# One of two small sends per group moved from SyncE's queue to ScalarE's in an eight-core language-model block

## The chip, the cores and the metric

The kernel runs on the 8 cores of one Trainium2 chip. Each core computes four of the 32 sequences by itself; the cores exchange nothing. The metric is the device time in microseconds of the slowest core. Engines are named as in the profile: PE (TensorE; PEld is its weight load), ACT (ScalarE), DVE (VectorE), POOL (GpSimd), SP (SyncE). A name with a q behind it (SPq, ACTq) is the engine's instruction queue, which also issues DMAs.

## The reference

Token ids of shape 32 x 512 are looked up in three tables (of width 256, 64 and 16, each multiplied by its own matrix to width 256); then comes one attention block with 16 heads of width 16, rotary positions and a causal softmax, and one gated feed-forward block, each behind a layer norm and with a residual sum:

```python
h = tok_ref(x, t0, t1, t2, w0, w1, w2)
h = h + attn_ref(layernorm(h), wq, bq, wk, bk, wv, bv, wp, bp)
h = h + ffn_ref(layernorm(h), W_r, W_k, W_v, mu_r, mu_k)
# attn: att = softmax(where(causal, rope(q) @ rope(k).T / 4, -inf)); y = att @ v
# ffn:  r = sigmoid(xr @ W_r); k = relu(xk @ W_k)**2; r * (k @ W_v)
```

The softmax subtracts each row's maximum, as usual. All values are float32.

## The kernel before

A core works through four batches (b = 0 to 3, one sequence of 512 tokens each) and, in each, through four groups of four heads; groups are counted through, G = 0 to 15. What each engine does, and in which order, is written out by hand in the table `ORDER` (lines 63 to 140): one string per engine, of units such as `T.5` (unit T of group 5). An engine executes its string strictly in order, and semaphores order the engines among each other.

For a group the units are:

- M0 to M5 (PE, line 434): scores of queries by keys into PSUM; DVE takes the row maxima out of them (L859, L855) into `rowmax`.
- T (PE, line 475): two transposes turn the maxima of the group into a 16 x 128 tile in PSUM. ACT copies it, rounded to the type fp32r, into the high part of `maxT` (L665, semaphore `max_hi_done`); DVE subtracts that from the PSUM tile and writes the low part (L867), which also gives the PSUM slot free.
- mh and ml (SP, line 359): two DMAs of 8 KB each send the high and the low part from `maxT` into rows 62 and 63 of each half of `qs`, the stack of queries. The rows of `ks` that stand against them hold -1. Both count on the semaphore `max_in`, and the first U of the group waits until both have landed.
- U0 to U5 (PE, line 451): scores again, of keys by queries, now with the maximum subtracted inside the product; ACT takes the exp of each (L653) from PSUM into `probs`. D0 to D3 (POOL, L1010) mask the diagonal blocks, V0 to V3 (PE, L465) multiply with the values into `ps_pv`.
- y (ACT, L660) copies `ps_pv` out; SP sends it on in five DMAs (unit yo, L373 and L376); rc, ro and rb (DVE, then SP, L381 and L387) form the inverse sums of the softmax and spread them by way of DRAM. POOL multiplies them in (L812).

PE's results other than V go through four PSUM slots: A, B and C of two banks, L of one. Each unit names its slot, and PE can't start it before the slot's last unit has been read out by ACT or DVE.

The units of different groups and batches are interleaved: behind T.5 on ACT, say, come the exps of group 4. The embedding, the q, k, v products, the projection and the feed-forward block of neighbouring batches fill the places between. On SP mh and ml stand behind each other in every group; between them and the next pair come the stack copies (sh, sl, L319: up to six DMAs of 128 KB), the y sends and the normalisers. Two early sets of stack copies (th, tl) are issued by ACT's queue.

Of the kernel before, what the change touches and what calls it, by code (L numbers as in the profile page):

```python
# [9 lines left out]
F32, F32R, BF16, I32, U32 = (mybir.dt.float32, mybir.dt.float32r, mybir.dt.bfloat16, mybir.dt.int32,  # L10
                             mybir.dt.uint32)
# [5 lines left out]
P = 128  # L17
NCORES = 8
B_ALL, T, C, H = 32, 512, 256, 16
# [8 lines left out]
E0, E1, E2 = 256, 64, 16  # L28
# [4 lines left out]
R64 = P // 2  # L33
KQK = 62
# [27 lines left out]

ORDER = {
# [6 lines left out]
    ),  # L70
# [28 lines left out]
    ),  # L99
    "act": (  # L100
# [13 lines left out]
    ),  # L114
    "dve": (
# [55 lines left out]
def tower(nc, ids, table, w_tok, w_qkv, b_qk, w_p, b_v, b_p, w_r, w_k, w_v, mu, cos_sin, consts, out):  # L171
    with ExitStack() as ctx:
        def sb(name, shape, dt=F32):
            return ctx.enter_context(nc.sbuf_tensor(name, shape, dt))

        def sem(name):
            return ctx.enter_context(nc.semaphore(name))
# [31 lines left out]
        qs = sb("qs", [P, HP, T], F32R)  # L209
# [5 lines left out]
        maxT = sb("maxT", [HG * TB, 2, 2, P], F32R)  # L215
        y_raw = sb("y_raw", [P, T])
        y = sb("y", [P, KC, T])
# [8 lines left out]
        h1 = (sb("h1", [P, TB, C]), xn)  # L226
# [8 lines left out]
        neg = h1[0][0:2].rearrange("p t c -> p (t c)")[:, 0:T]  # L235
# [9 lines left out]
        consts_set, emb_set, neg_set, stack_set, neg_in, warm_set, cast_done = (  # L245
            sem(x) for x in ("consts_set", "emb_set", "neg_set", "stack_set", "neg_in", "warm_set", "cast_done"))
# [15 lines left out]
        max_done, max_hi_done = sem("max_done"), sem("max_hi_done")  # L262
        max_in = [sem(f"max_in{g}") for g in range(NG)]
# [23 lines left out]
        def read_out(step, key):  # L287

            unit = (step, key)
            return emptied[SLOT[unit]], TURN[unit] + 1  # L290

        def own(b):

            return int(b == B - 1)

        def turn(b):

            return 0 if b == B - 1 else b
# [24 lines left out]
        def sync_part(sp, item, key):  # L323
            b = G = key
            g = G % NG
            if item == "loadqkv":
                sp.dma_start(stage, w_qkv.rearrange("(k p) c -> p k c", p=P)).then_inc(qkv_in, 16)
                sp.dma_start(bqk[:], b_qk).then_inc(qkv_in, 16)
            elif item == "loadrope":

                sp.wait_ge(gathered[TB - 1], 16)
                sp.dma_start(rope[:], cos_sin).then_inc(rope_in, 16)
                sp.dma_start(cst[:, TB, :], consts[:, 1, :]).then_inc(tri_in, 16)
            elif item == "loadrest":

                sp.wait_ge(gathered[TB - 1], 16)
                for to, of in ((wp, w_p), (wr, w_r), (wk, w_k), (wv, w_v)):
                    sp.dma_start(to, of.rearrange("(k p) c -> p k c", p=P)).then_inc(rest_in, 16)
                for to, of in ((bvcol[:], b_v), (bprow, b_p), (muc[:], mu)):
                    sp.dma_start(to, of).then_inc(rest_in, 16)  # L340
            elif item == "neg":

                sp.wait_ge(neg_set, 1)
                sp.wait_ge(stack_set, 2)
                for e in range(2):
                    sp.dma_start(ks[R64 * e + KQK:R64 * e + R64, :, :].bitcast(F32), neg.unsqueeze(1).to_broadcast([2, HP, T])).then_inc(neg_in, 16)
            elif item[:2] in ("sh", "sl"):

                stack_copies(sp, int(item[2]), int(item[1] == "l"), b, (0, 1) if b > 0 else (0,))
            elif item in ("mh", "ml"):  # L350

                j = int(item == "ml")
                if j == 0:
                    sp.wait_ge(max_hi_done, G + 1)
                else:
                    sp.wait_ge(*read_out("T", G))
                if G == 0:
                    sp.wait_ge(stack_set, 2)
                sp.dma_start(qs[KQK + j:P:R64, 2 * g:2 * g + 2, :].bitcast(F32), maxT[:, g % 2, j, :].bitcast(F32)
                             ).then_inc(max_in[g], 16)  # L360
            elif item in ("out0", "out1"):
                u = int(item[3])
                sp.wait_ge(fin_done[own(b)][u], turn(b) + 1)
                sp.dma_start(out[b][:, 2 * u:2 * u + 2, :], gate[own(b)][:, 2 * u:2 * u + 2, :]).then_inc(stored, 16)
            elif item == "yo":

                c = g // 2
                sp.wait_ge(y_out, G + 1)
                if G >= NG:

                    sp.wait_ge(hi_done[0]["y"], KC * (G // NG - 1) + c + 1)
                    sp.wait_ge(y_lo_done[c], G // NG)
                sp.dma_start(sums[:, g, :], y_raw[D:P:32, :]).then_inc(y_in[g], 16)  # L373
                for hd in range(HG):
                    row = 64 * (g % 2) + D * hd
                    sp.dma_start(y[row:row + D, c, :], y_raw[32 * hd:32 * hd + D, :]).then_inc(y_in[g], 16)  # L376
            elif item == "ro":
                sp.wait_ge(sums_done, G + 1)
                if G >= NG:
                    sp.wait_ge(inv_in[g], 16 * (G // NG))  # L380
                sp.dma_start(inv_dram[g].rearrange("h (q t) -> (h q) t", t=HG * T // P), inv_sums[:, g, :]).then_inc(inv_out[g], 16)  # L381
            elif item == "rb":
                c = g // 2
                sp.wait_ge(inv_out[g], 16 * (G // NG + 1))
                if G >= NG:
                    sp.wait_ge(y_norm, KC * (G // NG - 1) + c + 1)
                sp.dma_start(inv_rows[64 * (g % 2):64 * (g % 2) + 64, c, :],  # L387
                             inv_dram[g].unsqueeze(1).to_broadcast([HG, D, T])).then_inc(inv_in[g], 16)
# [247 lines left out]
        def scalar_part(act, item, key):  # L636
            b = G = key
            g = G % NG
# [22 lines left out]
            elif item == "T":  # L661
                act.wait_ge(filled, place("T", G))
                if G >= 2:
                    act.wait_ge(max_in[(g - 2) % NG], 32 * ((G - 2) // NG + 1))
                act.activation(maxT[:, g % 2, 0, :].rearrange("p (e t) -> p e t", e=2), ps[SLOT[item, key]][0:HG * TB, :, 0:R64], ACT.Copy  # L665
                               ).then_inc(max_hi_done, 1)
            elif item[0] == "E":
                tb = int(item[1])
                act.wait_ge(filled, place(item, b))
# [437 lines left out]
```

## Time and profile before

| | us |
|---|---|
| three runs, median (lowest, highest) | 294.48 (289.66, 294.52) |
| the profiled execution | 294.4 |
| span of its slowest core (core 6) | 292.7 |
| spans of its eight cores | 281.8 to 292.7 |

The span runs from the first to the last instruction of a core. The profiled execution's rows are those of core 6 unless a row says otherwise. A group of instructions is given with its line in the kernel, its engine and operation, what it writes and reads, its count and its busy time; "idle before" is the time in which the engine stood still ahead of it, with what ended it. In a timeline the columns are start in us, length in us, engine, line, operation, tiles and count, and in brackets the idle time before. Neighbouring pieces of one kind are merged into one row (x2), whose length then covers both.

### The profile page before, as it was taken

The numbers are of one execution on the slowest core, as the hardware profiler recorded it, in microseconds if no ns is written. First come the engines' busy times: TensorE is split into PE (matmuls) and PEld (weight loads), VectorE is DVE, ScalarE is ACT, GpSimd is POOL, SyncE is SP. The second block draws the span as 40 slices with busy tenths as digits, with TensorE's granted clock in tenths as the row PEclk, the third lists the DMA queues.
The fourth block names the chain that finished last, engine by engine and source line by source line (L and its number), as shares of the span: only waits on it lengthen the run. The fifth ranks groups of instructions, "written<-read, shape, count | busy, mean of one in ns | idle before, by whom it ended". The sixth has DMA issues, their size and how long they took to land.

```text
span 292.7 us, 6065 instructions; the slowest of 8 cores (281.8 to 292.7 us)
## 1 busy us (share of the span) xinstructions
PE 266.8 (91%) x2068; PEld 175.3 (60%) x2068; DVE 218.3 (75%) x546; ACT 167.3 (57%) x262; POOL 169.2 (58%) x211
## 2 busy tenths in 40 slices
PE   8888749999999999999999999999999998978992
PEld 3466527875645445555766767576447665447892
DVE  6033238599988989688989885998995896676955
ACT  1136041251478837377667967726897867753870
POOL 4347403686456856535776655777783766746521
PEclk9999575999999996899999999999999999999999
DMA  5999961412401634411421252174133112000004
GB/s 129 124 94 179 105 82 43 140 38 91 143 6 52 203 68 114 155 28 48 142 82 22 67 177 56 46 174 132 31 122 118 42 51 74 3 1 2 0 2 143
DMA packets 19668, 24.35 MB, mean 83 GB/s; under 512 B 6853, under 2 KB 11030, under 8 KB 19638
## 3 DMA queue, kind: packets, MB, share of 16 engines
q1 hardware_dynamic: 17910, 19.64, 23.8%
q0 software_dynamic: 768, 2.75, 9.1%
q10 hardware_dynamic: 960, 1.57, 1.6%
q8 instruction: 17, 0.28, 0.4%
q14 instruction: 13, 0.11, 0.1%
HBM read 7.17 MB, written 2.20 MB: 32 GB/s over the span
## 4 chain that ended last, share of the span: by engine, by line
PE 50%; DVE 16%; DMA 13%; POOL 7%; issue 6%; ACT 3%; SPq 2%; ACTq 0%; DVEq 0%; POOLq 0%
DMA emb<-in_table,row_id 8%; PE ps_pv L465 8%; PE ps_L L575 3%; PE ps_L L520 3%; DVE ps_C L859 3%; PE ps_A L498 3%; PE ps_C L498 3%; DVE ps_B L859 3%; DMA inv_dram<-inv_sums 2%; PE ps_L L533 2%; PE ps_B L451 2%; PE ps_C L434 2%; ACT probs L653 2%; DVE ps_A L859 2%; PE ps_A L451 2%
## 5 line engine op out<-in xcount | busy, mean ns | idle before, releaser
L1010 POOL TENSOR_SCALAR_AFFINE_SELECT probs<-probs 128x512 f32<-128x512 f32 x64 | 41.4, 656 | 43.4 <-ACT probs L653 36.8
L465 PE MATMUL ps_pv<-probs,vx 128*17 128x128 f32 (+3 forms) x512 | 44.7, 449 | 0.7 <-POOL probs L1010 0.5
L859 DVE CUSTOM_DVE_ANT_0 ps_C<-ps_C,cst 128x512 f32<-128x512 f32 (+1 forms) x52 | 31.5, 646 | 4.2 <-PE ps_C L434 4.0
L653 ACT ACTIVATE probs<-ps_A 128x1024 f32<-128x1024 f32 (+2 forms) x34 | 30.1, 884 | 7.8 <-PE ps_A L451 7.6
L653 ACT ACTIVATE probs<-ps_B 128x1024 f32<-128x1024 f32 (+2 forms) x33 | 29.3, 887 | 7.2 <-PE ps_B L451 6.4
L653 ACT ACTIVATE probs<-ps_C 128x1024 f32<-128x1024 f32 (+2 forms) x29 | 25.3, 871 | 10.9 <-PE ps_C L451 7.6
L859 DVE CUSTOM_DVE_ANT_0 ps_B<-ps_B,cst 128x512 f32<-128x512 f32 (+1 forms) x44 | 27.5, 664 | 4.2 <-PE ps_B L434 4.2
L1018 POOL DMA_INDIRECT emb<-in_table,row_id x16 | 16.3, 1019 | 14.6 <-PE ps_B L486 7.6
L465 PEld LDWEIGHTS ps_pv<-probs,vx 128*17 128x17 f32 x512 | 10.2, 97 | 18.6 <-issue 8.6
L859 DVE CUSTOM_DVE_ANT_0 ps_A<-ps_A,cst 128x384 f32<-128x384 f32 (+1 forms) x32 | 18.9, 632 | 2.5 <-PE ps_A L434 2.3
L1048 POOL TENSOR_TENSOR hb<-h,bias_p 128x512 f32<-128x512 f32 x8 | 10.3, 1294 | 17.3 <-DVE bias_p L905 12.0
L840 DVE BATCH_NORM_STATS2 ln_stats<-h 128x6 f32<-128x256 f32 x28 | 10.4, 413 | 12.9 <-ACT h L680 12.8
L859 DVE DVE_READ_ACCUMULATOR2_ANT rowmax<- 128x1 f32 x128 | 17.7, 138 | 0.0
L931 DVE SCALAR_TENSOR_TENSOR rot<-ps_L,bqk,rope 128x512 f32<-128x512 f32 x20 | 14.1, 744 | 4.3 <-PE ps_L L520 2.9
L434 PE MATMUL ps_C<-ks,qs 62*128 62x128 f32 (+3 forms) x92 | 15.9, 377 | 0.3 <-DVE rowmax L859 0.3
L451 PE MATMUL ps_A<-qs,ks 64*128 64x256 f32 (+3 forms) x94 | 14.8, 356 | 1.2 <-DVE rowmax L859 0.6
L790 POOL TENSOR_TENSOR qk_lo<-rot,qk_hi 128x1024 fp32r<-128x1024 f32 x6 | 14.3, 2382 | 2.7 <-ACT qk_hi L702 2.7
L434 PE MATMUL ps_B<-ks,qs 62*128 62x512 f32 (+3 forms) x80 | 13.8, 379 | 1.1 <-ACT embT L672 0.4
L451 PE MATMUL ps_B<-qs,ks 64*128 64x384 f32 (+3 forms) x84 | 14.2, 370 | 0.4 <-ACT probs L653 0.2
L855 DVE TENSOR_REDUCE rowmax<-ps_A 128x4 f32<-128x1024 f32 (+1 forms) x13 | 12.7, 974 | 1.4 <-PE ps_A L434 1.4
L830 POOL TENSOR_TENSOR mix_lo<-mix_k,mix_hi 128x512 fp32r<-128x512 f32 x7 | 9.4, 1340 | 7.5 <-ACT mix_hi L727 7.4
L594 PE MATMUL ps_pv<-warm 128*128 128x512 bf16 x50 | 13.5, 380 | 0.0
(356 smaller groups left out, 717.2 us busy)
## 6 DMA issues: line engine op xcount, KB each, us to landing
qs<-qk_hi SPq DMA_DIRECT2D x28, 128.0 KB, 2.6
ks<-qk_hi SPq DMA_DIRECT2D x28, 128.0 KB, 2.6
ks<-qk_lo SPq DMA_DIRECT2D x14, 128.0 KB, 2.6
qs<-qk_lo SPq DMA_DIRECT2D x14, 128.0 KB, 2.8
y<-y_raw SPq DMA_DIRECT2D x48, 32.0 KB
inv_rows<-inv_dram SPq DMA_DIRECT2D x12, 128.0 KB
out_h<-gate SPq DMA_DIRECT2D x6, 256.0 KB, 2.2
probs<-in_w_qkv SPq DMA_DIRECT2D x1, 768.0 KB, 6.0
```

Of the source, the lines that this page charges most:

```text
L434: mm = pe.matmul(tiles[e][:, j, :], qs[R64 * e:R64 * e + KQK, hp, P * tb:P * tb + P], ks[R64 * e:R64 * e + KQK, hp, 0:width], start=not se ...
L451: mm = pe.matmul(bank(item, key, e)[:, width * j:width * j + width], ks[rows, hp, P * sbk:P * sbk + P], qs[rows, hp, P * sbk:T], start=(j ...
L465: mm = pe.matmul(ps_pv[32 * hd:32 * hd + D + 1, P * sbk:T], vx[par][:, sbk, HG * g + hd, :], probs[sbk][:, hd % 2, hd // 2, :], start=(sbk ...
L498: mm = pe.matmul(bank(item, key)[:, C * j:C * j + C], embT[0:n, tb, c, :], wtok[0:n, c, :], start=(c == 0), stop=(c == EC - 1))
L594: pe.matmul(ps_pv[:].rearrange("p (k t) -> p k t", t=P), warm[:], warm[:].unsqueeze(1).to_broadcast([P, TB, P]), start=True, stop=True, sk ...
L653: act.activation(to, src, ACT.Exp, scale=SCALE).then_inc(emptied[SLOT[item, key]], 1)
L790: engine.tensor_tensor(qk_lo[:, c], rot[0][:], qk_hi[:, c].bitcast(F32), ALU.subtract).then_inc(qk_lo_done, 1)
L855: dve.tensor_reduce(rowmax[:, g % 2, :, :, tb], src, AX.X, ALU.max).then_inc(emptied[SLOT[item, key]], 1)
L859: dve.tensor_tensor_reduce(out=src, in0=src, in1=mask[:, T - width:T], scale=1.0, scalar=LOWEST, op0=ALU.add, op1=ALU.max, accum_out=rowma ...
L931: dve.scalar_tensor_tensor(out=rot[m][:, j, :], in0=bank(item, key), scalar=bqk[:, 2 * c + j:2 * c + j + 1], in1=rope[:, m, :], op0=ALU.ad ...
L1010: pool.affine_select(out=diag, in_=diag, compare_op=ALU.is_ge, fill=0.0, base=0, pattern=[[0, HG], [1, P]], channel_multiplier=-1).then_in ...
L1018: pool.indirect_dma_start(out=emb[:, tb, 0:EW], out_offset=None, in_=table, in_offset=bass.IndirectOffsetOnAxis(ap=row_id[:, TB * b + tb:T ...
```

## The change

The high part's send (unit mh) leaves SP's order and enters ACT's, in every group directly behind T, the copy that makes the high part. There it waits for that copy (`max_hi_done`) and, in group 0, for the stacks to have been cleared, as it did on SP. The low part's send (ml) stays on SP in its place. Nothing else in either order changes; sources, destinations, sizes and counts are the same.

```diff
     "sp": (
-        "loadqkv.0 loadrope.0 loadrest.0 sh0.0 neg.0 sl0.0 mh.0 ml.0 sl1.0 sh1.0 mh.1 ml.1 yo.0 mh.2 ml.2 sl0.1 sh0.1 "
+        "loadqkv.0 loadrope.0 loadrest.0 sh0.0 neg.0 sl0.0 ml.0 sl1.0 sh1.0 ml.1 yo.0 ml.2 sl0.1 sh0.1 yo.1 ro.0 ml.3 "
...
     "act": (
-        "tl0.0 th0.0 n10.1 v1.0 E3.2 h0.2 x0.1 x1.1 E2.2 hi1.0 h1.2 th1.0 T.0 U0.0 U1.0 tl1.0 v0.1 v1.1 U2.0 hi0.1 T.1 "
+        "tl0.0 th0.0 n10.1 v1.0 E3.2 h0.2 x0.1 x1.1 E2.2 hi1.0 h1.2 th1.0 T.0 mh.0 U0.0 U1.0 tl1.0 v0.1 v1.1 U2.0 hi0.1 "
+        "T.1 mh.1 U3.0 U4.0 U5.0 U0.1 y.0 U1.1 E1.3 T.2 mh.2 U2.1 U3.1 n10.2 U4.1 U5.1 x0.2 U0.2 U1.2 U2.2 U3.2 y.1 x1.2 "
...
-            elif item in ("mh", "ml"):
-
-                j = int(item == "ml")
-                if j == 0:
-                    sp.wait_ge(max_hi_done, G + 1)
-                else:
-                    sp.wait_ge(*read_out("T", G))
+            elif item == "ml":
+
+                sp.wait_ge(*read_out("T", G))
                 if G == 0:
                     sp.wait_ge(stack_set, 2)
-                sp.dma_start(qs[KQK + j:P:R64, 2 * g:2 * g + 2, :].bitcast(F32), maxT[:, g % 2, j, :].bitcast(F32)
+                sp.dma_start(qs[KQK + 1:P:R64, 2 * g:2 * g + 2, :].bitcast(F32), maxT[:, g % 2, 1, :].bitcast(F32)
                              ).then_inc(max_in[g], 16)
...
+            elif item == "mh":
+
+                act.wait_ge(max_hi_done, G + 1)
+                if G == 0:
+                    act.wait_ge(stack_set, 2)
+                act.dma_start(qs[KQK:P:R64, 2 * g:2 * g + 2, :].bitcast(F32), maxT[:, g % 2, 0, :].bitcast(F32)
+                              ).then_inc(max_in[g], 16)
```

## Rows read from the trace of the kernel before

**Rows 1.** The cores: span and mean granted TensorE clock of each.

```profile
core 5: 281.8 us, clock 0.997
core 6: 292.7 us, clock 0.959
```

**Rows 2.** The page, part 1: busy us (share of the span) xinstructions.

```profile
PE 266.8 (91%) x2068; PEld 175.3 (60%) x2068; DVE 218.3 (75%) x546; ACT 167.3 (57%) x262; POOL 169.2 (58%) x211
```

**Rows 3.** Waits of PEld: line, waited for, us in total, times, longest.

```profile
PEld ps_A L451 <- ACT probs L653: 2.7, 7, 0.7
```

**Rows 4.** Line 359: ns minimum/median/maximum, first and last start in us.

```profile
L359 SPq DMA_DIRECT2D qs<-maxT x32: 495/558/602, 70.7 to 245.6; - x32
```

**Rows 5.** Waits of SP's queue, same columns as Rows 3.

```profile
SPq L359 <- ACT maxT L665: 35.4, 9, 18.7
```

**Rows 6.** Line 319 on ACT's queue, same columns as Rows 4.

```profile
L319 ACTq DMA_DIRECT2D ks<-qk_hi x4: 617/617/618, 55.6 to 68.5; - x4
```

**Rows 7.** Timeline of ACT and its queue, 53.5 to 58.2 us.

```profile
53.63 0.61 ACTq L319 DMA_DIRECT2D ks<-qk_lo  x1
53.74 0.49 ACT L672 ACTIVATE embT<-ps_C 128x384 f32<-128x384 f32 x1
...
56.86 0.62 ACTq L319 DMA_DIRECT2D ks<-qk_hi  x1
57.58 1.09 ACT L630 ACTIVATE xn<-h,ln_shift,ln_rstd 128x256 f32<-128x256 f32 x2 [3.36 <-POOL ln_shift L1033]
```

**Rows 8.** Timeline of all engines at the maxima copy of group 0.

```profile
70.37 0.27 ACT L665 ACTIVATE maxT<-ps_C 16x128 fp32r<-16x128 f32 x1 [3.20 <-PE ps_C L475]
...
70.66 1.23 SPq L359 DMA_DIRECT2D qs<-maxT  x2
70.67 0.28 DVE L867 TENSOR_TENSOR maxT<-ps_C,maxT 16x128 fp32r<-16x128 f32 x1 [0.71 <-ACT maxT L665]
```

**Rows 9.** Timeline of ACT behind the maxima copy of group 2.

```profile
90.61 0.27 ACT L665 ACTIVATE maxT<-ps_C 16x128 fp32r<-16x128 f32 x1 [0.46 <-PE ps_C L475]
90.78 0.78 ACT L653 ACTIVATE probs<-ps_A 128x768 f32<-128x768 f32 x1
...
94.05 0.57 ACT L653 ACTIVATE probs<-ps_C 128x512 f32<-128x512 f32 x1
```

**Rows 10.** Timeline of PE's weight loads, 94.5 to 95.1 us.

```profile
94.67 0.18 PEld L451 LDWEIGHTS ps_C<-qs,ks 64*128 64x128 f32 x2 [0.30 <-ACT probs L653]
```

**Rows 11.** Timeline of ACT at the maxima copies of groups 12 and 13.

```profile
211.47 0.25 ACT L665 ACTIVATE maxT<-ps_A 16x128 fp32r<-16x128 f32 x1
...
212.11 0.78 ACT L653 ACTIVATE probs<-ps_C 128x768 f32<-128x768 f32 x1
...
222.84 0.79 ACT L653 ACTIVATE probs<-ps_A 128x768 f32<-128x768 f32 x1
```

**Rows 12.** Timeline of PE's weight loads in the same two stretches.

```profile
212.94 0.30 PEld L451 LDWEIGHTS ps_C<-qs,ks 64*128 64x128 f32 x4 [0.48 <-ACT probs L653]
...
223.68 0.19 PEld L451 LDWEIGHTS ps_A<-qs,ks 64*128 64x128 f32 x2 [0.26 <-ACT probs L653]
```

**Rows 13.** Timeline of SP's queue, 211 to 242 us, its first row.

```profile
210.91 2.24 SPq L376 DMA_DIRECT2D y<-y_raw  x3
```

**Rows 14.** Timeline of ACT: first activation behind the copies of groups 5 and 11.

```profile
127.86 0.81 ACT L653 ACTIVATE probs<-ps_B 128x768 f32<-128x768 f32 x1 [0.35 <-PE ps_B L451]
...
202.92 0.60 ACT L660 ACTIVATE y_raw<-ps_pv 128x512 f32<-128x512 f32 x1 [1.03 <-DMA y<-y_raw]
```

**Rows 15.** The chain that ended last, 222 to 242 us: start, length, what.

```profile
222.96 0.55 SPq L359
...
237.11 3.83 DMA inv_rows<-inv_dram
```

**Rows 16.** Timeline of PE: first product of batch 2's projection.

```profile
245.37 0.47 PE L575 MATMUL ps_L<-wp_hi,mix_hi 128*128 128x256 f32 x2 [0.64 <-POOL mix_lo L816]
```

29 rows, old and new, of the table ORDER are left out of this document.

## The prediction

> **What bounds the kernel now.** I read the cores first [rows 1]: the slowest, core 6, has a span of 292.7 us at a mean granted clock of 0.959, core 5 one of 281.8 us at 0.997, so a good part of the spread between cores is clock, which no change to a queue touches. The profiled execution took 294.4 us for that span, 1.7 us lie around it, and it stands at the median of the three runs (294.48 us); the sum is made on 294.4 us. The engine totals [rows 2] show TensorE (PE) busy for 91% of the span and ScalarE (ACT) for 57%. PE runs a fixed order and is nearly full; ACT is not, but it feeds PE: it empties the PSUM slots A, B, C that PE must have back. The waits of the weight loads [rows 3] show this: on slot A alone PE waited seven times for an exp of ACT, 2.7 us in all. What counts is therefore not ACT's share but whether, right behind a maxima copy, ACT has a backlog, and whether PE waits for a piece of it.
>
> **What moves.** Sixteen issues, one per group, leave SP for ACT. Both orders keep everything else. On SP the 32 issues of the line that sends maxima take 558 ns each in the median, 495 to 602 ns [rows 4], so SP loses 16 x 0.56 = 9.0 us of issuing. Data, bytes, semaphore counts and the low part's send stay.
>
> **The price on ACT.** An issue on ACT's queue of another transfer, 128 KB instead of 8 KB, takes 617 ns [rows 6]; the last of a row of six ends at 56.86 + 0.62 = 57.48 and the next activation starts at 57.58, 0.10 us later [rows 7]. An activation can run beside an issue: the one at 53.74 runs under the issue of 53.63, but it stands ahead of it in ACT's order. The new issue can't hide like that, because it waits for the copy just ahead of it, so ACT is empty when it starts. SP shows how soon after the copy it goes out: the first copy ends at 70.37 + 0.27 = 70.64 and SP's issue starts at 70.66 [rows 8]. Now, with a backlog, the next activation starts ahead of the copy's end: at 90.78 where the copy ends at 90.88 [rows 9]. So a copy with a backlog behind it costs ACT 0.10 (the overlap lost) + 0.02 + 0.56 (the same 8 KB on SP is the nearest kind) + 0.10 = 0.78 us. With the ends of the issue, 0.495 and 0.62, it is 0.71 to 0.84 us. Everything behind the send in ACT's order waits: exps, the h, x, v and z copies, and through them the masks on POOL and the P times V products on PE.
>
> **How much of it reaches PE.** Ten of the sixteen copies (groups 1, 2, 3, 6, 8, 10, 12, 13, 14, 15) have a next activation that starts before the copy's end, as at 90.78; group 7's follows at once. The other five have an idle stretch behind them that swallows all of it (group 0; group 11 with 1.03 us) or a part (group 5: 0.35 us) [rows 14]. ACT gets 10 x 0.78 = 7.8 us later in sum, with the parts of groups 4, 5, 7 and 9 about 9 us. What PE sees, by where it next waits:
> - Group 2: the activations run on without a gap through the exp at 94.05 + 0.57 [rows 9], and PE takes up slot C at 94.67 after 0.30 us of waiting for it [rows 10]. 0.78 us arrive there; a mask on POOL that PE soon waits for anyway takes back some 0.25. I count 0.5.
> - Group 12: the exp at 212.11 ends at 212.89 [rows 11] and PE's load follows at 212.94 after waiting 0.48 us for it [rows 12]. Direct: 0.75.
> - Group 13: the exp of 222.84 ends at 223.63 [rows 11], PE's load is at 223.68 after 0.26 us of waiting [rows 12]. Direct: 0.7.
> - Groups 5, 6, 7 and 14, read likewise: group 5's exps run behind each other from 127.86 on with 0.35 us of idle ahead of them [rows 14], so 0.4 is left; the others come out alike. 4 x 0.4 = 1.6.
> - Groups 1 and 3: an idle stretch of ACT, or a slot with half a microsecond of room, follows; 0.2 each, 0.4.
> - Groups 0, 4, 8, 9, 10, 11 and 15: nothing, since ACT idles again before PE waits for a piece.
>
> Together 0.5 + 0.75 + 0.7 + 1.6 + 0.4 = 3.95 us of local delays. PE also waits for things that they don't move, and there they are given back: ahead of batch 2's projection it idles 0.64 us for a chain that comes over SP, DMA and POOL [rows 16], and short waits for VectorE stand all over the kernel. I keep three quarters: 3.0 us.
>
> **What SP gives back.** The low part's send is issued behind the high part's. It can go 0.3 us earlier where SP was idle: VectorE's subtraction ends at 70.67 + 0.28 = 70.95, while SP was occupied by the first send until 70.66 + 0.56 = 71.22 [rows 8]; and 0.56 us earlier where SP was in arrears. No wait of PE for this transfer is among PE's waits, so an earlier landing buys nothing by itself. SP's relief counts where the chain that ended last runs over it: from the first send at 222.96 through the y transfers and the normalisers to 237.11 + 3.83 = 240.94 [rows 15], reaching PE at 245.37 after the 0.64 us [rows 16]. That comes 0.3 us earlier. ACT's wait of 1.03 us for a y transfer [rows 14] shrinks by up to 0.56, but the new send occupies ACT in that very stretch. I credit 0.5 us in all; the ends are 0 and 9.0 us, the latter only if SP were the bound, and SP's own waits say otherwise: 35.4 us in nine waits were spent at this line for ACT's copy [rows 5].
>
> **When both queues issue.** The copy of group 12 ends at 211.47 + 0.25 = 211.72 [rows 11], in the middle of three y issues on SP from 210.91 to 213.15 [rows 13]. In the stretches read, issues of the two queues never fall together, so the price of an overlap is unknown: between 0 (they run side by side) and one issue of 0.56 us (one waits for the other). Five copies (groups 2, 3, 10, 11, 12) end while SP is issuing, two of them with a direct path to PE. I take half of 0.56 for each of these two, 0.6 us together.
>
> The Trainium skill, page "Perfetto Trace Analysis", section "Per-instruction lifecycle: what the profiler-reported window actually captures", says that the descriptor generator is shared by the issuing sequencers and locked by one at a time. By that rule each overlap is charged in full, 1.1 us instead of 0.6, and the second rival below becomes likelier.
>
> **Sum.** 3.0 + 0.6 - 0.5 = 3.1 us; 294.4 + 3.1 = 297.5 us, 1.1% slower.
>
> **The rivals.**
> - *All of it stays.* PE is 91% full, so a delay once taken is not given back: ACT's whole 9 us arrives, less the credit of 0.5: 302.9 us. For it: PE's short waits for ACT are many and ACT's pieces stand back to back. Against it: in groups 0, 4, 9, 10, 11 and 15 ACT idles before PE asks. It is over 2% from 5.9 us on, when seven tenths of ACT's added time reach PE. Chance 0.13.
> - *The two queues exclude each other.* The five overlapped copies cost 0.56 more each and all the local delays are kept: 3.95 + 2.8 = 6.75 us, 301.2 us. For it: SP's issues follow each other with hardly a gap [rows 13]. Against it: only two of the five lead straight to PE. Chance 0.10.
> - *Hidden.* The 0.78 us are swallowed by ACT's idle time and by PE's waits for VectorE and POOL: 294.4 us, within 1 us. For it: nowhere would the delay carry over from one group's copy to the next. Chance 0.22.
> - *Faster, the other side.* SP holds the batches' tails: the chain of [rows 15] spends 18 us on SP's queue and its transfers, and each group's y transfers go out 0.3 to 0.56 us earlier. If four such stretches each gave 0.56 to PE, and ACT's delay were hidden, it is 292.2 us; over 2% (288.5 us) needs eleven. It decides where PE's wait behind that chain is longer than the delay on ACT. Chance 0.10, of which 0.04 over 2%.
> - *The forecast*, 1.5 to 5 us slower: 0.45.
>
> **Range and chances.** The forecast's own range is 295.9 to 299.4 us; the ends of the issue price move it by 10 x 0.06 = 0.6 us either way. Another mix of granted clocks takes the slowest core from 289.66 to 294.52 us in the runs before, so the lower end, which takes in the hidden case, reaches to 292.5; the upper end takes in the second rival and stops at 302. About 2% is what a measurement of this kernel can tell from no change. Slower by over 2% (above 300.4 us): 0.10 from the first rival, 0.07 from the second, 0.03 from the forecast's tail, 0.20. Faster by over 2%: 0.04. Within: 0.76.
>
> **What will show it.** ACT's queue has 16 issues of qs from maxT of 0.50 to 0.62 us, some above 0.7 only if the queues exclude each other. The next activation comes 0.65 to 0.75 us after the copy's end instead of 0.1 us before it. PE's waits for ACT's exps grow by 2 to 4 us in total, most at groups 2, 12 and 13. SP's idle time at its maxima line stays, and its issue of the low part follows VectorE within 0.05 us where SP was idle. I am wrong if PE's waits for ACT stay as they are (hidden), if the issue is far shorter on ACT, or if PE's wait at batch 2's projection is what changes the end.

## The result, and the profile after

The changed kernel is 1.1% slower: the ratio of after to before is 1.0108, with a 95% interval of 1.0068 to 1.0149 (12 runs of each; the medians of all of them are 295.99 and 294.5 us). In some executions the cores of one die show a lower granted clock and the time is longer; every ratio below leaves those out, so it need not be the quotient of the medians. The profiled execution took 293.3 us. Its cores, as in [rows 1]:

```profile
core 0: 291.5 us, clock 0.977
core 5: 285.5 us, clock 0.997
```

The slowest core is one with a lower mean clock again, so the two pages can't be set side by side span for span. Core 5 had the clock 0.997 both times, and there the span grew from 281.8 to 285.5 us, by 3.7 us. The page of after, part 1 and the shares by engine of the chain that ended last:

```profile
PE 261.5 (90%) x2068; PEld 172.8 (59%) x2068; DVE 217.8 (75%) x546; ACT 167.8 (58%) x262; POOL 168.7 (58%) x211
...
PE 56%; DVE 14%; issue 8%; DMA 8%; ACT 8%; POOL 3%; ACTq 2%; DVEq 0%; POOLq 0%
```

The shares are those of [rows 2] within a point: nothing does more work. In the chain ACT now holds 8% and its queue 2%. The two lines that send maxima (ns minimum/median/maximum, first and last start):

```profile
L668 ACTq DMA_DIRECT2D qs<-maxT x16: 517/518/1089, 69.4 to 244.6; - x16
```

```profile
L355 SPq DMA_DIRECT2D qs<-maxT x16: 531/577/675, 69.7 to 244.9; - x16
```

Sixteen issues on ACT's queue, sixteen left on SP's; against [rows 4] an issue costs 518 ns on ACT where it took 558 on SP. One in sixteen took 1089, more on that below.

**Where the time comes from.** Waits of the weight loads, then of the matmuls, for exps of ACT (us in total, times, longest):

```profile
PEld ps_A L447 <- ACT probs L649: 5.0, 9, 1.0
PEld ps_C L447 <- ACT probs L649: 3.1, 4, 1.3
PEld ps_B L447 <- ACT probs L649: 2.2, 4, 0.8
```

```profile
PE ps_A L447 <- ACT probs L649: 1.9, 5, 0.8
PE ps_C L447 <- ACT probs L649: 1.1, 2, 0.8
PE ps_B L447 <- ACT probs L649: 0.6, 2, 0.4
PE ps_C L430 <- ACT probs L649: 0.4, 2, 0.2
```

On slot A seven waits of 2.7 us [rows 3] have become nine of 5.0. The matmuls' own waits for exps add up to 1.9 + 1.1 + 0.6 + 0.4 = 4.0 us, where the two such rows of before come to 0.7 us:

```profile
PE ps_A L451 <- ACT probs L653: 0.5, 2, 0.3
PE ps_B L451 <- ACT probs L653: 0.2, 1, 0.2
```

The growth of 3.3 us is about the size of the result. How one of these waits arises, on core 5 in group 12, on ACT:

```profile
202.22 1.02 ACT L649 ACTIVATE probs<-ps_B 128x1024 f32<-128x1024 f32 x1
203.14 0.25 ACT L661 ACTIVATE maxT<-ps_A 16x128 fp32r<-16x128 f32 x1
203.42 0.52 ACTq L668 DMA_DIRECT2D qs<-maxT  x1
204.06 0.60 ACT L746 ACTIVATE x2T<-ps_L 128x512 f32<-128x512 f32 x1 [0.67 <-PE ps_B L447]
204.55 0.81 ACT L649 ACTIVATE probs<-ps_C 128x768 f32<-128x768 f32 x1
```

and on PE's weight loads at its end:

```profile
205.41 0.30 PEld L447 LDWEIGHTS ps_C<-qs,ks 64*128 64x128 f32 x4 [1.28 <-ACT probs L649]
```

The copy ends at 203.39, the issue runs from 203.42 to 203.94, the next activation starts at 204.06: ACT stands still for 0.67 us. It has work waiting (before, the next activation started 0.09 us ahead of this copy's end on every core, as in [rows 9] for group 2), so all behind it is late, the exp of slot C ends at 205.36, and PE, which waited 0.48 us for this exp in [rows 12], now waits 1.28.

**A stretch to measure by.** The whole time carries the spread of the clocks. I therefore read off one stretch of PE's timeline on every core: from the transposes of group 1's maxima to the first of the last batch's transposes of emb into slot C. On core 5, after:

```profile
73.50 0.22 PE L471 MATMUL ps_C<-cst,rowmax 64*16 64x64 f32 x2
...
263.34 0.41 PE L504 MATMUL ps_C<-cst,emb 128*128 128x128 f32 x2 [0.72 <-DVE emb L628]
```

That is 189.84 us; the same two points on core 5 of before are 73.07 and 259.78, 186.71 us. "The stretch" below is the median over the cores whose granted clock stayed at its full level (2.4 GHz) in between. Before 186.71, after 189.91: 3.2 us more, as much as the ratio says. The cores of one execution lie between 185.62 and 188.03 (before) and 189.83 and 190.36 (after), so a difference of less than about 0.5 us isn't told.

### The profile page after: what moved, and what is told of

Its sections match the earlier page's. It is cut to its first block, busy times and chain, and to the rows that moved or that the text cites. A ratio compares the mean times of both kernels' runs of the same rounds, so it can differ in the third digit from the quotient of the medians.

```text
span 291.5 us, 6065 instructions; the slowest of 8 cores (285.5 to 291.5 us)
## 1 busy us (share of the span) xinstructions
PE 261.5 (90%) x2068; PEld 172.8 (59%) x2068; DVE 217.8 (75%) x546; ACT 167.8 (58%) x262; POOL 168.7 (58%) x211
## 4 chain that ended last, share of the span: by engine, by line
PE 56%; DVE 14%; issue 8%; DMA 8%; ACT 8%; POOL 3%; ACTq 2%; DVEq 0%; POOLq 0%
PE ps_pv L461 9%; DMA emb<-in_table,row_id 7%; PE ps_L L571 5%; ACT probs L649 4%; PE ps_L L516 4%; DVE ps_B L862 3%; PE ps_C L494 3%; PE ps_A L447 3%; PE ps_A L494 3%; PE ps_B L447 3%; PE ps_C L430 2%; PE ps_L L582 2%; PE ps_B L430 2%; DVE ps_C L862 2%; PE ps_C L447 2%
## 5 line engine op out<-in xcount | busy, mean ns | idle before, releaser
L461 PE MATMUL ps_pv<-probs,vx 128*17 128x128 f32 (+3 forms) x512 | 42.9, 437 | 0.4 <-POOL probs L1013 0.2
L447 PEld LDWEIGHTS ps_A<-qs,ks 64*128 64x128 f32 x94 | 8.0, 185 | 9.8 <-ACT probs L649 5.0
```

The lines of the kernel that those rows point to most:

```text
L447: mm = pe.matmul(bank(item, key, e)[:, width * j:width * j + width], ks[rows, hp, P * sbk:P * sbk + P], qs[rows, hp, P * sbk:T], start=(j ...
L461: mm = pe.matmul(ps_pv[32 * hd:32 * hd + D + 1, P * sbk:T], vx[par][:, sbk, HG * g + hd, :], probs[sbk][:, hd % 2, hd // 2, :], start=(sbk ...
```

## The experiments

The theory: behind each copy ACT stands empty while it waits for the copy's semaphore, issues the send and starts again, and this reaches PE where ACT had a backlog and PE needs one of its pieces. Rivals: the cost comes from something that a second sending queue brings whatever its place (SP's order, landing times, the two queues against each other), or from ACT's wait for its own copy and not from the issue.

**The issue one step later.** The send stays on ACT's queue, but in thirteen groups it stands behind the next activation:

```diff
+BEHIND_NEXT = (1, 2, 3, 5, 6, 7, 8, 9, 10, 12, 13, 14, 15)
+for G in BEHIND_NEXT:
+    k = ORDER["act"].index(("mh", G))
+    ORDER["act"][k:k + 2] = [ORDER["act"][k + 1], ORDER["act"][k]]
```

> The send stays on ACT's queue, but in the thirteen groups other than 0, 4 and 11 it stands one unit later, behind the next activation. Theory (the change costs because ACT stands empty while it waits for its own copy and issues: 0.65 us from the copy's end to the next activation, 0.09 us before): the issue of 0.52 us now runs under an activation of 0.6 to 1.0 us, the next activation follows its neighbour as before the change, PE gets nothing late; with what SP gives back 294.0 to 294.5 us, ratio 0.997 to 1.000 to the kernel before. Rival (the issues cost as such, because two queues share something, or because the high part lands later): the time stays at 1.1% over the kernel before, ratio 1.008 to 1.011.

Measured: 293.99 us against 294.62 before, ratio 0.9992 (0.9945 to 1.004); the stretch 186.34, 0.4 us under before. ACT behind group 2's copy, core 5:

```profile
81.48 0.27 ACT L665 ACTIVATE maxT<-ps_C 16x128 fp32r<-16x128 f32 x1 [0.45 <-PE ps_C L475]
81.65 0.79 ACT L653 ACTIVATE probs<-ps_A 128x768 f32<-128x768 f32 x1
81.78 0.56 ACTq L672 DMA_DIRECT2D qs<-maxT  x1
82.44 0.81 ACT L653 ACTIVATE probs<-ps_B 128x768 f32<-128x768 f32 x1
```

The same issue of 0.56 us now runs under the exp of 0.79, and ACT's activations follow each other. Sixteen issues on ACT's queue, sixteen fewer on SP's, the same bytes and landings: all that a second queue brings is still there, and the cost is gone. The first rival is out. It doesn't beat the kernel before either.

**Only the groups put at nothing, only the other nine.** Both keep the change for some groups and put the others back on SP. The first set, below, are the groups from which the prediction expected nothing on PE. ACT has a backlog behind the copies of 8, 10 and 15 too, but was expected to idle again before PE asks for a piece. The second set is `ON_ACT = (1, 2, 3, 5, 6, 7, 12, 13, 14)`.

```diff
+ON_ACT = (0, 4, 8, 9, 10, 11, 15)
+ORDER["act"] = [u for u in ORDER["act"] if u[0] != "mh" or u[1] in ON_ACT]
+ORDER["sp"] = [v for u in ORDER["sp"] for v in ([("mh", u[1]), u] if u[0] == "ml" and u[1] not in ON_ACT else [u])]
...
```

> Only the sends of groups 0, 4, 8, 9, 10, 11 and 15 move to ACT, directly behind the copy; the other nine stay on SP. These are the groups from which the prediction expected nothing on PE, since ACT idles again before PE waits for a piece. Theory: 0 to 0.4 us, ratio 0.999 to 1.001. Rival (every send on ACT costs alike, 3.2 us / 16 = 0.2 us each): 7 x 0.2 = 1.4 us, ratio 1.005.

> The counterpart: only the sends of groups 1, 2, 3, 5, 6, 7, 12, 13 and 14 move to ACT. Theory: nearly the whole cost of the change, 3.0 to 3.7 us, ratio 1.010 to 1.013. Rival (all alike): 9 x 0.2 = 1.8 us, ratio 1.006.

Measured: the seven groups 293.97 us, ratio 1.0005 (0.996 to 1.0049), the stretch 0.4 under before; the nine groups 296.7 us, ratio 1.0137 (1.0089 to 1.0185), the stretch 189.76, 3.05 over. The nine carry nearly the whole cost. About 0.4 us of theirs isn't in after: group 1's issue is a long one here (see below), and PE is 0.51 us late at group 2's transposes, in after 0.12. In that kernel the matmuls' waits for exps are 1.9 + 0.8 + 0.5 + 0.4 + 0.2 = 3.8 us, in after 4.0.

**The wait alone.** All sends are SP's again, but ACT still waits at each mh for its own copy (`act.wait_ge(max_hi_done, G + 1)`) and then issues nothing:

```diff
+ORDER["sp"] = [v for u in ORDER["sp"] for v in ([("mh", u[1]), u] if u[0] == "ml" else [u])]
...
                 act.wait_ge(max_hi_done, G + 1)
-                if G == 0:
-                    act.wait_ge(stack_set, 2)
-                act.dma_start(qs[KQK:P:R64, 2 * g:2 * g + 2, :].bitcast(F32), maxT[:, g % 2, 0, :].bitcast(F32)
-                              ).then_inc(max_in[g], 16)
```

> All sends stay on SP as before the change, but ACT waits behind each maxima copy for that copy's semaphore, and issues nothing. Theory: of the 0.74 us by which the change delays the next activation, the wait makes about 0.2 us (the lost overlap of 0.09, 0.03 until the wait ends, and the start of the next activation) and the issue about 0.55 us; so 0.2 / 0.74 of the cost, 0.8 us, ratio 1.003. Rival (draining ACT is what costs, the issue would be hidden): 2.5 to 3 us, ratio 1.009.

Measured: 294.39 us, ratio 1.0036 (0.999 to 1.0081), but the stretch 185.62, 1.1 us under before. ACT, core 2, group 2:

```profile
83.68 0.27 ACT L666 ACTIVATE maxT<-ps_C 16x128 fp32r<-16x128 f32 x1 [0.46 <-PE ps_C L476]
83.98 0.81 ACT L654 ACTIVATE probs<-ps_A 128x768 f32<-128x768 f32 x1
```

The next activation comes 0.03 us behind the copy's end instead of 0.09 ahead of it (median over the copies with a backlog): the wait costs 0.12 us per copy, as I had it. Of the 0.8 us that I expected for the sum nothing is to be seen. The two measures point to opposite sides and neither is far from none. Where the stretch gets shorter can be read: at group 14's transposes PE is 0.22 us behind the kernel before, and at batch 2's projection 1.15 us ahead of it, because seven of the eight cores hardly wait there (see "Where it is given back"). Why they don't stays open. That the wait alone isn't the cost is settled.

**Twice the issue.** Behind each high part the same 8 KB are sent once more into a spare tile, and who counts the landings counts 48 instead of 32:

```diff
+        spare = sb("spare", [HG * TB, 2, P], F32R)
...
+                act.dma_start(spare[:, g % 2].bitcast(F32), maxT[:, g % 2, 0, :].bitcast(F32)).then_inc(max_in[g], 16)
```

> As the changed kernel, with a second send of the same high part behind the first on ACT's queue (8 KB into a spare tile, counted on the same semaphore). Theory: the cost is ACT's blocked time, so one more issue of 0.52 to 0.56 us per group adds as much again as 0.55 of the first 0.74 us did, and some groups that had room lose it: from the first scores to the end of batch 3's transposes PE takes 3 to 4 us more than in the changed kernel, in all 6.5 to 7.5 us over the kernel before, ratio 1.021 to 1.025. Rival (the first send's cost is a fixed loss of order, absorbed from then on): under 1.5 us more, ratio below 1.016.

Measured: 305.18 us against 294.83 before (3.5% more, four runs, no interval), the stretch 196.64, 9.9 us over before. ACT, core 1, group 2:

```profile
84.41 0.27 ACT L662 ACTIVATE maxT<-ps_C 16x128 fp32r<-16x128 f32 x1 [0.60 <-PE ps_C L472]
84.70 0.54 ACTq L669 DMA_DIRECT2D qs<-maxT  x1
85.28 0.54 ACTq L671 DMA_DIRECT2D spare<-maxT  x1
85.92 0.81 ACT L650 ACTIVATE probs<-ps_A 128x768 f32<-128x768 f32 x1 [1.24 <-issue]
```

The direction is the theory's, the size isn't: I had expected a second issue to cost about what the first did, and it cost twice that. Per copy ACT loses 1.33 us here (gap 1.24 behind the copy's end plus the 0.09 of overlap), 0.74 in after, 0.12 with the wait alone; what reaches the stretch is 9.9, 3.2 and nothing. Summed over the copies (medians of the cores), the gaps behind them grow by 8.4 us from before to after, since ACT idled behind some of them before, and by 9.1 us from after to here. Of the first 3.2 us came out, under four tenths, of the second 6.7, three quarters. The first part of a delay fits into ACT's idle stretches and the slots' room, and what is added behind that is passed on (shortly ahead of batch 2's projection PE is 4.1 us late in after and 10.2 here; both get 1.5 to 1.6 back there, see below, which takes away more of the smaller delay). The second send also moves the count at which PE may start, but that isn't what PE waits for: on core 1 the matmuls' waits for exps are 5.0 + 1.7 + 1.3 + 1.2 + 0.6 + 0.3 = 10.1 us, in after on the same core 3.9, and among PE's waits is none for a transfer of maxima, on any core.

**No high part at all.** The send is left out everywhere and the counts wait for 16 instead of 32, so the output lacks the high part of the maxima:

```diff
-                act.wait_ge(max_hi_done, G + 1)
...
-                act.dma_start(qs[KQK:P:R64, 2 * g:2 * g + 2, :].bitcast(F32), maxT[:, g % 2, 0, :].bitcast(F32)
-                              ).then_inc(max_in[g], 16)
+                pass
```

> No send of the high part at all, on neither queue; its rows in qs stay zero and the waits count one landing instead of two. The kernel so leaves out the high part of the maxima. It shows SP's relief alone. Theory: SP isn't the bound, 0 to 0.5 us less than before, ratio 0.998 to 1.000. Rival (SP's queue holds the batches' tails, so the change gave back several us and its true cost is larger): 2 us or more less, ratio 0.993 or lower.

Measured: 294.03 us against 294.83, ratio 0.9971 (0.9906 to 1.0036); the stretch 0.4 us under before. SP's largest wait is what it was, for VectorE instead of for ACT's copy:

```profile
SPq L355 <- DVE maxT L866: 40.2, 11, 18.0
```

This is all that SP's relief can be worth, with the transfer itself gone too: 0.4 us at most, which can't be told from none.

**Pairs of groups.** The same edit as above with `ON_ACT = (13, 14)` and `ON_ACT = (2, 12)`:

> Only the sends of groups 13 and 14 move to ACT. Theory: PE is held by 0.77 us at group 12's second 384-wide score product and 0.55 us at group 13's, and gets nearly all of it back where it waits ahead of batch 2's projection (the products V of group 13 and the projection): 0 to 0.4 us at the end, ratio 1.000 to 1.002. Rival (PE is full, a delay stays): 1.3 us, ratio 1.0045.

> Only the sends of groups 2 and 12 move to ACT. Theory: local delays add up as the slot waits show them one by one, 0.5 to 0.6 us at group 2 and 0.75 to 0.8 us at group 12, with no wait behind them that takes them back: 1.3 us at the end, ratio 1.004 to 1.005. Rival (a delay of each of the nine is worth the same, 3.7 / 9 = 0.4 us): 0.8 us.

Measured: groups 13 and 14 296.03 us, ratio 1.0054 (1.0002 to 1.0105), the stretch 0.4 over before; groups 2 and 12 296.71, ratio 1.002 (0.9959 to 1.0082), the stretch 1.7 over. The ratio of the first and the stretch of the second are a little above what was expected (the second's ratio is below, its interval takes in both), and the timelines show why. In the first kernel on core 3 at group 13, and in the second on core 5 at group 2:

```profile
213.16 0.25 ACT L668 ACTIVATE maxT<-ps_C 16x128 fp32r<-16x128 f32 x1
213.44 0.95 ACTq L675 DMA_DIRECT2D qs<-maxT  x1
214.49 0.81 ACT L656 ACTIVATE probs<-ps_A 128x768 f32<-128x768 f32 x1 [1.08 <-PE ps_B L578]
```

```profile
89.43 1.10 ACTq L675 DMA_DIRECT2D qs<-maxT  x1
90.63 0.81 ACT L656 ACTIVATE probs<-ps_A 128x768 f32<-128x768 f32 x1 [1.23 <-issue]
```

The issue takes 0.95 or 1.10 us instead of 0.51 to 0.57. On every core and in every kernel this is the first maxima send on ACT's queue; in after it is group 0's, where ACT idles for 3.78 us and it costs nothing. So the two pairs were run again with group 0 ahead of them, `ON_ACT = (0, 13, 14)` and `ON_ACT = (0, 2, 12)`:

> Groups 13 and 14 as in the earlier run, and group 0's send on ACT as well, where ACT idles for 3.8 us. In every kernel so far the first maxima send on ACT's queue took 0.95 to 1.10 us and the others 0.51 to 0.57, wherever the first stood. Theory: the surplus of 0.55 us of the first send moves to group 0 and is hidden there; group 13's issue takes 0.52 to 0.54 us, the next activation follows the copy by 0.65 us instead of 1.15, and PE between group 1's maxima and the last transposes takes 0 to 0.3 us more than before (with 13 and 14 alone 1.0 us with the first send), ratio 1.000 to 1.002. Rival (the long issue belongs to the stretch, not to being the first): group 13's issue stays at 0.95 to 1.09 us and the cost at 1.0 us.

> Groups 2 and 12 as in the earlier run, with group 0's send on ACT as well. Theory: group 2's issue falls from 1.09 to 0.55 us, and PE's added time between group 1's maxima and the last transposes from 1.8 to 1.3 us (0.5 to 0.6 at group 2, 0.8 at group 12), ratio 1.004 to 1.005. Rival (group 2 costs 1.0 us and more whatever its issue takes): it stays at 1.8 us.

Measured: 294.57 us, ratio 1.0041 (0.9987 to 1.0094), the stretch 0.35 under before; and 295.23 us, ratio 1.0035 (0.9992 to 1.0078), the stretch 1.1 over. Group 2's issue with group 0 ahead of it, core 5 of the second:

```profile
87.57 0.56 ACTq L675 DMA_DIRECT2D qs<-maxT  x1
88.23 0.81 ACT L656 ACTIVATE probs<-ps_A 128x768 f32<-128x768 f32 x1 [0.69 <-ACT maxT L668]
```

The long issue has moved to group 0. Groups 2 and 12 keep most of their cost; groups 13 and 14 make PE 0.84 + 0.46 us late and have given all of it back before the stretch ends. The ratio of this kernel, 1.0041, is above the 1.000 to 1.002 that I had expected, but its interval takes in no change; that all is given back rests on the stretch.

**Where it is given back.** How far PE is behind the kernel before, point by point along the stretch (medians of the cores at full clock, counted from the transposes of group 1's maxima). The column of a group's send gives the lag at the transposes of the next group's maxima; that of group 14 gives it at the transposes of group 12's y (L541), shortly ahead of the projection:

| send of group | 1 | 2 | 3 | 4 | 5 | 6 | 7 | 8 | 9 to 11 | 12 | 13 | 14 | batch 2's projection | 15, to the end |
|---|---|---|---|---|---|---|---|---|---|---|---|---|---|---|
| after, us late | 0.12 | 0.92 | 1.16 | 1.00 | 1.19 | 1.53 | 1.99 | 2.27 | 2.25 | 2.95 | 3.73 | 4.13 | 2.61 | 3.21 |
| step | 0.12 | 0.80 | 0.24 | -0.16 | 0.19 | 0.34 | 0.46 | 0.28 | -0.02 | 0.70 | 0.78 | 0.40 | -1.52 | 0.60 |

The steps upward sum to 4.91 us; 1.52 go back at one place. PE there on core 5, first before, then after:

```profile
232.16 1.00 PE L465 MATMUL ps_pv<-probs,vx 128*17 128x256 f32 x16 [0.28 <-POOL probs L1010]
...
234.51 0.36 PE L575 MATMUL ps_L<-wp_hi,mix_hi 128*128 128x256 f32 x1 [0.63 <-POOL mix_lo L816]
```

```profile
235.36 1.49 PE L461 MATMUL ps_pv<-probs,vx 128*17 128x384 f32 x24
...
237.62 0.48 PE L571 MATMUL ps_L<-wp_hi,mix_hi 128*128 128x256 f32 x2
```

Before, PE waited 0.28 + 0.63 = 0.91 us there for POOL; after, it comes late and finds all of it ready. From those transposes of y to the projection PE takes 3.45 us where nothing holds it. Before takes 3.95 to 5.52 us on its eight cores, after 3.44 to 3.83, and so does every kernel in which groups 13 and 14 stand on ACT. In the kernel with groups 0, 13 and 14 the place gives back 1.54 us, all that those two had cost and a little more. In the one with groups 0, 2 and 12, PE is 0.79 us late behind group 2 and loses 0.74 more at group 12, 0.17 go in the long stretch between and 0.27 at this place (it takes 3.74 to 5.18 us), and 1.1 us are left at the end. So it isn't PE's lateness as such that is given back. Two cautions: before's cores differ by 1.6 us at this place, so tenths aren't told there, and in the kernel with the wait alone, which moved no send, it takes 3.45 to 3.83 us on seven of eight cores. The chain behind this wait sets out at group 13's send [rows 15]; my reading is that a delay taken before it moves the chain too and stays, and one taken behind it moves PE alone and goes. The two runs bear it out, but the chain was not moved by itself in any, so this remains a reading.

## Why the prediction held, point by point

The forecast was 3.1 us and 1.1% slower; the ratio gives 1.1% and the stretch 3.2 us. The median time of 295.99 us is 1.5 us under the predicted 297.5 and inside the range. Three terms of the sum were off, one of them without anything behind it, and that the sum fits to 0.1 us is in part luck.

- *The price on ACT, 0.78 us per copy.* Measured 0.74: overlap lost 0.09, start of the issue 0.03, issue 0.52, restart 0.10. Only the issue was mis-sized, taken from SP's 0.56. The next activation comes 0.60 to 0.69 us behind the copy's end where there is a backlog; 0.65 to 0.75 was forecast. Summed over the copies ACT gets 8.4 us later, where about 9 was forecast.
- *Local delays, 3.95 us.* Measured 4.91, so 1.0 too little. Group 12 was 0.75 and is 0.70, group 13 0.7 and 0.78, group 14 0.4 and 0.40, groups 1 and 2 together 0.7 and 0.92, group 3 0.2 and 0.24, group 7 0.4 and 0.46. Groups 5 and 6 were 0.8 together and show 0.53. Groups 8 and 15 were put at nothing and show 0.28 and 0.60; the step "nothing, since ACT idles again before PE waits" was wrong for these two. In the kernel with only the seven groups that were put at nothing they show as well, 0.33 us at group 8 and 0.32 at group 15. Its sum hides them, since PE gets 0.96 us sooner over the projection there. For groups 0, 4, 9, 10 and 11 the step held.
- *Three quarters kept.* 3.21 of 4.91 us were kept, 0.65. The size is near and the picture was not right: I had it given back at that projection and in short waits for VectorE all over the kernel, and 1.52 of the 1.70 us go back at the projection, 1.18 us of which are what groups 13 and 14 had cost. The 0.7 us that I had called direct for group 13 come to nothing at the end. Of the signs of being wrong that I had named, the last, that PE's wait at this projection changes the end, is there in part: it takes back a third of the local delays.
- *Both queues issuing, 0.6 us.* Wrong: nothing. This is the term that failed outright. On core 5 at 203.42 ACT's issue of 0.52 us lies wholly within one of SP's:

```profile
203.19 2.20 SPq L372 DMA_DIRECT2D y<-y_raw  x1
```

  Whether SP issues meanwhile or not, ACT's issue takes 0.51 to 0.57 us: 0.52 in group 12 on every core, 0.56 in group 2, where SP issues, and 0.56 in group 1, where it doesn't. SP's own behind it takes its 0.57 to 0.60 (group 13: ACT's at 215.31, SP's at 215.62 for 0.57). The one issue of 0.95 or 1.09 us per core isn't an overlap's either, though I had said that an issue above 0.7 would mean that the queues exclude each other: it is the first of its kind. Single y issues of 1.2 to 2.2 us occur in after, but before has them too, up to 1.9 us, with nothing else on ACT's queue. The rival in which the queues exclude each other is out. The Trainium skill, page "Perfetto Trace Analysis", section "Per-instruction lifecycle: what the profiler-reported window actually captures", has one issuing sequencer at a time holding the descriptor generator. The measured windows of ACT's queue don't lengthen, so for a sum like this one the measurement decides: no charge for the overlap.
- *SP's relief, -0.5 us.* At most 0.4 by the run without the send, and not to be told from none. SP was no bound, as its waits said. The low part does go out sooner (SP issues 0.03 us behind VectorE's subtraction). "No wait of PE for this transfer" was read off core 6 alone: on core 1 of before PE waits 0.7 + 0.2 = 0.9 us for sends of maxima, and on no core of after. In the median of the cores nothing comes of it. The 0.6 too much and the credit of 0.5 too much nearly cancel, and the 1.0 too little of the local delays is mostly eaten by more being given back (1.7 us where 1.0 was forecast): the sum is closer than its terms.
- *The rivals.* All stays (8.5 us): fallen, 3.2. The queues exclude each other (6.75 us): fallen, see above. Hidden: fallen, it is hidden only if the issue stands one step later. Faster: fallen, SP's relief can't be told from nothing.

## What to carry to other kernels

A DMA issue on a compute engine's queue right behind the instruction whose result it sends empties that engine for wait, issue and restart (here 0.74 us for 8 KB); one instruction later in the order it runs under the next activation and is free. Judge such a move by whether the engine has a backlog at that place and whether PE waits for one of its pieces, not by the engine's busy share of 58%. Taking issues off a queue that mostly waits buys nothing, and a delay that costs little once may not cost as little twice.

## What the runs showed of the hardware that was not expected

- The first maxima send on ACT's queue takes 0.95 or 1.09 us on every core and in every kernel, wherever it stands, all later ones 0.51 to 0.57. SP's queue shows no such first one at this line (531 to 675 ns in after), and ACT's queue had issued other transfers before [rows 6]. Why stays open.
- Issues on ACT's and SP's queues run beside each other and neither gets longer: ACT's of 0.52 us within one of SP's, SP's of 0.57 us begun 0.31 us behind ACT's.
- The cost is far from linear: 0.12 us per copy gave nothing, 0.74 gave 3.2 us, 1.33 gave 9.9 us (ahead of batch 2's projection 0.2, 4.1 and 10.2 us).
